# The second expert matrix read in place: TensorE takes its address from a register

### What is the reference?

```python
logits = x @ router_W + router_b
w, idx = jax.lax.top_k(logits, K)                 # K = 2 of E = 8
w = jax.nn.softmax(w, axis=-1)
gates = jnp.einsum('bske,bsk->bse', jax.nn.one_hot(idx, E, dtype=x.dtype), w)
...
h = xhat[:, :, None, :] * ln_g + ln_b
a = jax.nn.gelu(jnp.einsum('bseh,ehf->bsef', h, W1) + b1, approximate=False)
y = jnp.einsum('bsef,efh->bseh', a, W2) + b2
y = y + x[:, :, None, :]
out = jnp.einsum('bseh,bse->bsh', y, gates)
```

### What does the change do?

`wcur` gets only W1, b1 and b2 (644 columns); W2 moves to the end of each expert's row in `w12`. In the output products TensorE loads the tile's expert number into a register of its own and reads the chunk of W2 in `w12` at the address worked out from it. Two waits, for the table and for W2's load, stand once ahead of the tiles on TensorE.

```diff
-W1_AT, W2_AT, B1_AT, B2_AT = 0, FF, 2 * FF, 2 * FF + FC
-WW = B2_AT + P
+W1_AT, B1_AT, B2_AT = 0, FF, FF + FC
+W2_AT = B2_AT + P
+WW = W2_AT + FF
...
                 pe.wait_ge(a_sb, i + 1)
                 if not isinstance(i, int) or i >= 2:
                     pe.wait_ge(yo_sb, i - 1)
+                e = pe.value_load(expertI[0:1, bass.ds(i, 1)], min_val=0, max_val=E - 1)
                 for c in range(FC):
-                    ins = mm(ps[:, YB + par, 0:P], hid[:, par, c, :],
-                             wcur[:, ring, W2_AT + P * c:W2_AT + P * (c + 1)], c == 0, c == FC - 1)
+                    w2 = w12[:, bass.ds(e, 1), W2_AT + P * c:W2_AT + P * (c + 1)]
+                    ins = mm(ps[:, YB + par, 0:P], hid[:, par, c, :], w2.rearrange("p o w -> p (o w)"),
+                             c == 0, c == FC - 1)
                 ins.then_inc(y_ps, 1)
...
             pe.wait_ge(kh_sb, G * L)
             pe.wait_ge(bpx_sb, L)
+            pe.wait_ge(table_sb, 1)
+            pe.wait_ge(w2_in, 16 * E)
...
                 e = dve.value_load(expertI[0:1, bass.ds(i, 1)], min_val=0, max_val=E - 1)
-                dve.tensor_copy(wcur[:, ring, :], w12[:, bass.ds(e, 1), :].rearrange("p o w -> p (o w)")).then_inc(wc_sb, 1)
+                dve.tensor_copy(wcur[:, ring, 0:W2_AT], w12[:, bass.ds(e, 1), 0:W2_AT].rearrange("p o w -> p (o w)")).then_inc(wc_sb, 1)
```

### What did one profiled run look like?

How to read it: one execution, slowest core, us unless ns; L and a number is a source line. 1 busy time by engine, 2 the same in 40 slices (tenths; PEclk the granted TensorE clock), 3 DMA queues, 4 the chain that set the end, 5 groups by cost and what they waited for, 6 DMA issues and landing times.

```text
span 514.2 us, 8555 instructions
## 1 busy us (share of the span) xinstructions
PE 388.9 (76%) x2702; PEld 287.9 (56%) x2702; DVE 308.1 (60%) x949; ACT 223.7 (44%) x475; POOL 200.0 (39%) x226
## 2 busy tenths in 40 slices
PE   0688895996977713999999056988785786859797
PEld 0465453563645713999998034555462454547676
DVE  5596458676775873665664237176669646673623
ACT  0345574272434202555655024765555163415232
POOL 7780433227063246000000568667424062253333
PEclk9875997696788555999999566698788698979899
DMA  6940000001010012222221110101000000000001
GB/s 161 326 104 1 2 0 2 0 1 37 5 43 17 26 40 69 57 61 66 66 62 56 47 43 10 32 11 33 1 0 1 0 2 1 0 2 20 1 21 42
DMA packets 30830, 18.89 MB, mean 37 GB/s; under 512 B 6304, under 2 KB 28749, under 8 KB 30797
## 3 DMA queue, kind: packets, MB, share of 16 engines
q1 hardware_dynamic: 27359, 13.84, 9.5%
q0 software_dynamic: 2048, 4.20, 2.8%
q10 hardware_dynamic: 1390, 0.43, 0.3%
HBM read 12.17 MB, written 6.29 MB: 36 GB/s over the span
## 4 chain that ended last, share of the span: by engine, by line
PE 47%; DVE 30%; ACT 6%; issue 6%; DMA 4%; POOL 4%; SPq 1%; ACTq 1%; POOLq 0%; DVEq 0%
PE ps L773 37%; DVE mpad L1272 7%; PE ps L866 3%; PE ps L871 3%; DVE xn L1192 2%; DMA Pr<-expert_rows 2%; DVE rs L1176 2%; DVE rt L1175 2%; DVE st6w L1186 2%; PE ps L901 2%; ACT Z L624 1%; POOL expert_rows L464 1%; DVE rt L1174 1%; POOL wcur L500 1%; DVE xa L1192 1%
## 5 line engine op out<-in xcount | busy, mean ns | idle before, releaser
L633 ACT ACTIVATE Pr<-ps 128x512 f32<-128x512 f32 x96 | 53.5, 594 | 69.3 <-PE ps L773 68.8
L773 PE MATMUL ps<-Z,K 128*128 128x512 f32 (+1 forms) x216 | 77.4, 460 | 5.6 <-DVE w L1410 3.2
L1272 DVE TENSOR_REDUCE mpad<-ps 128x4 f32<-128x308 f32 x128 | 52.1, 471 | 45.5 <-PE ps L773 45.5
L773 PE MATMUL ps<-K,Z 96*128 96x308 f32 x128 | 43.7, 434 | 32.3 <-DVE mpad L1272 22.0
L500 POOL DMA_INDIRECT wcur<-expert_out,getI x32 | 30.4, 948 | 93.0 <-DMA expert_out<-Pr 81.7
L457 POOL TENSOR_TENSOR Z<-qf,Z 32x512 fp32r<-32x512 f32 x32 | 40.6, 1267 | 56.5 <-ACT qf L615 52.5
L747 ACT ACTIVATE Pr<-ps,wcur 128x128 f32<-128x128 f32 x156 | 44.6, 369 | 40.1 <-PE ps L773 40.1
L773 PEld LDWEIGHTS ps<-K,Z 96*128 96x128 f32 x128 | 27.0, 227 | 50.0 <-DVE mpad L1272 30.9
L773 PEld LDWEIGHTS ps<-Z,K 128*128 128x128 f32 (+1 forms) x216 | 40.6, 203 | 21.0 <-issue 9.7
L464 POOL DMA_INDIRECT expert_rows<-xh,rowI x32 | 32.2, 1005 | 45.1 <-DVE rowI L1352 36.2
L773 PE MATMUL ps<-Pr,wcur 128*128 128x128 f32 x312 | 44.0, 286 | 0.0
(11 more groups left out here) (217 smaller groups left out, 663.6 us busy)
## 6 DMA issues: line engine op xcount, KB each, us to landing
w<-in_L_ffn_W SPq DMA_DIRECT2D x16, 256.0 KB, 5.5
Pr<-expert_rows SPq DMA_DIRECT2D x39, 64.0 KB, 1.8
expert_out<-Pr SPq DMA_DIRECT2D x39, 64.0 KB, 1.6
X<-in_x SPq DMA_DIRECT2D x4, 256.0 KB, 3.9
out<-X SPq DMA_DIRECT2D x3, 256.0 KB, 2.3
w<-in_L_ffn_b SPq DMA_DIRECT2D x1, 512.0 KB, 6.4
expert_rows<-xh,rowI POOLq DMA_INDIRECT x32, 2.2
wcur<-expert_out,getI POOLq DMA_INDIRECT x32, 2.5
```

The lines of the kernel that those rows point to most:

```text
L633: eng.activation(Pr[:, n % 2, g, :], ps[:, S0 + i % 2, :], ACT.Exp, scale=SCALE).then_inc(p_sb, 1)
L773: return nc.tensor.matmul(o, w, x, start=start, stop=stop)
L1272: dve.tensor_reduce(mpad[:, t, at:at + HG], ps[:, F + j % 3, 0:KG].rearrange("p (h k) -> p h k", h=HG), AX.X, ALU.max).then_inc(mx_done, 1)
```

### How long did it take before?

| | |
|---|---|
| median of 3 runs | 528.07 us (526.26 to 528.89) |
| span of the profiled execution | 514.2 us |
| its mean granted TensorE clock | 0.824 |
| busy over the span: PE, PEld | 388.9 us, 287.9 us |
| busy over the span: DVE, ACT, POOL | 308.1 us, 223.7 us, 200.0 us |
| the expert tiles' stretch | about 200 to 280 us |

### Faster or slower?

Slower: a run takes 1.5% more time than it did.

The changed kernel takes 536.27 us (533.75 to 537.57), the kernel before in the same comparison 528.25 us: 8.0 us more, ratio 1.0154 with a 95% interval of 1.0118 to 1.019.

A forecast was written before the change was run, and what follows sets the result against it. The prediction took TensorE to set the pace in the expert stage. A 13.7 us stall less about 1 us of row waits was put at 12.5 us, so 528.07 + 12.5 = 540.5 us, range 528 to 556.

The forecast's parts named there:

- the step that counts a tile's stall: Expert stage, TensorE's output products: load partly hidden, partly stalling the array, 0.35 us a tile, 13.7 us over 39 tiles.
- The shorter copy saves nothing: Expert stage, VectorE's weight copy: losing 512 of 1156 columns gives 0.34 us a tile, 12 us in all, none on the path.
- Load and address arithmetic at 0.4 to 0.8 us: TensorE's queue, behind the gelu wait: one register load a tile plus address arithmetic, put at 0.4 to 0.8 us.
- One microsecond back from TensorE's waits for a tile's rows: Expert stage: quicker VectorE brings earlier stores and loads on the DMA queue, cutting 1.5 us of row waits by about 1 us.
- The way to the other side: TensorE's queue in the expert stage: load and arithmetic hide entirely, only row waits shrink, 527 us; within 0.5% had chance 0.18.

### Why was the prediction right, and where its sizes were off?

The prediction forecast 540.5 us, 12.5 us more than before, from a load on TensorE that stalls the array. Measured were 536.27 us, 8.0 us more. The direction and the mechanism were right, and the size was too large by half: the step that counts a tile's stall did not hold.

- *Cause of the result.* TensorE's load of the expert number stands between the wait for the gelu and the output products that need it, and it stretches the time from the gelu's end to the output products from 0.46 to 0.92 us (medians). The expert stage grew from 81.9 and 82.5 us (two traces of the unchanged kernel) to 89.9 us, by 7.4 to 8.0 us, where the timed runs grew by 8.0 us. With the load moved ahead of those waits the stage took 83.4 us; with only the load added to the unchanged kernel it grew by 4.4 us, and that kernel took 535.76 us; with W2 (the expert's second matrix) read in place at a fixed address and no load, the tiles kept their 2.00 us. So in the stage neither the in-place read nor the shorter copy made the difference. The sum does not close to the microsecond: the kernel with the fixed address still took 2.2 us more than the unchanged one in timed runs, outside the stage, for a reason that was not found.
- *The shorter copy saves nothing, since TensorE does not wait for it: right.* VectorE's copy of an expert's weights fell from 763 to 497 ns. With the load gone and the copy still short, the pace stayed at 2.00 us a tile. The saving was estimated in proportion to the columns, 0.34 us; it was 0.27 us, since the shorter copy takes more time per column (497 ns for 644, 763 ns for 1156).
- *Load and address arithmetic at 0.4 to 0.8 us: right, at its upper end.* One load is 302 ns, the register operations behind it 151 ns, an assertion 18 ns and the first address about 65 ns; with the gaps between them it is 0.76 us from the load's start to the first weight load (median). The last tile, which has no other product ahead of it, agrees: its output products begin 0.05 us after the gelu's end in the unchanged kernel and 0.82 us after it in the changed one.
- *A stall of the array of 0.35 us in each of 39 tiles, 13.7 us in all: the term that was mis-sized.* Before, 0.46 us passed between the gelu's end and the output products, and part of the load hides in this slack. The interval grew by another 0.46 us; half of that is 0.23 us, and 0.21 us a tile was paid (8.0 us over 39 tiles). The step that missed is that a tile's stall was counted on its own. TensorE works on two tiles in turn: while output products are late, the next tile's gelu is already running, and so the delay is shared by two tiles. The loop of hidden products, gelu, load and output products is 2.16 + 0.04 + 1.14 + 0.92 = 4.26 us for two tiles. Without the load it needs by estimate 2.18 + 0.04 + 1.14 + 0.05 = 3.41 us, with the 0.05 us of the last tile; that is less than the 4.00 us that two tiles took, and so it set no pace before. With the load done twice the interval grew by another 0.77 us, the stage by 13.9 us and the time by 15.3 us: half of 0.77 us in 39 tiles is 15.0 us. There is luck in how near the sum came: the interval grew by more than the 0.35 us assumed, and counted whole for each tile its 0.46 us would have given 17.9 us.
- *One microsecond back from TensorE's waits for a tile's rows: not found.* They are 1.4 us in 72 us after, 1.5 us before.
- *The way to the other side* was that the queue hides the load entirely. Behind the wait it did not: the interval doubled. Moved ahead of the waits, the load begins only 0.21 us before the gelu ends, as the hidden products still stand ahead of it in the queue, and the output products begin 0.67 us after the gelu's end.

### What carries over to other kernels?

An engine that is busy 99% of a stretch has little time in its queue's waits to give away, here 0.46 us a tile for work that takes 0.76 us. Before putting a register load on it, look up the time between the last release and its next instruction, and put the load ahead of that wait if it must be there. If two units of work are in flight, a longer latency costs only what makes the loop of both longer than the work of both, shared by two; work out that loop from the timeline, not the stall of one unit. Work taken from an engine that already runs ahead of the path turns into its idle time.

### What did the runs show of the hardware?

A register load from on-chip memory took 302 ns on TensorE's queue, about as on VectorE's (304 ns), and 0.65 us from its start to the next load's, with the register operations and gaps in between. The queue runs ahead of the array: in the changed kernel the load ran while the array was still on the preceding hidden products (it began at 251.598 us, their last matmul at 252.119 us), so a good part of the 0.92 us was hidden even there. With nothing ahead of it, in the last tile, load and address cost 0.77 us. Two executions of the same unchanged kernel had spans of 514.2 and 524.0 us while their expert stages took 81.9 and 82.5 us; two waits of ScalarE of 7.9 and 6.6 us, outside the stage, stand in the longer one alone. One and the same stretch of 5.0 us at a granted clock of 1.00 took 6.6 us in the other trace at 0.75. A difference of a few microseconds between single traces should therefore be looked for by stage before it is put down to a change.
